# Low part of the gate weights on GpSimd, and the decay product ahead of the state addition, in a Mamba-2 mixer kernel

### What does this kernel compute?

```python
proj = einsum('bsd,od->bso', rms_normed(x), in_proj_w)
gate, hBC, dt = proj[..., :8192], proj[..., 8192:18432], proj[..., 18432:]   # 128 heads of 64
hBC = silu(causal_conv(hBC, conv_w, conv_b))        # hid 8192, B 8 x 128, C 8 x 128
dt = softplus(dt + dt_bias); A = -exp(A_log)
hid_dt = hid * dt                                   # in chunks of 128 tokens
Y_diag = einsum(C . B * L, hid_dt)                  # L = exp(segsum(A dt)), lower triangle
states = einsum(B, exp(A_cs[-1] - A_cs), hid_dt)    # "hid decayed to the end of its chunk"
Y_off  = einsum(C, states of former chunks, exp(A_cs))
y = Y_diag + Y_off + D * hid
yg = y * silu(gate)
out = residual + rmsnorm_by_group(yg) * gnorm_w @ out_proj_w.T
```

### What does the change do?

In every tile but the very first, the low part of the gate weights is made by GpSimd, behind the masked rows, and no longer by VectorE at the start of its tile. GpSimd adds the state part of the former tile behind the decay product of this tile, and no longer ahead of it.

```diff
 VectorE, tile():
-                if not opening:
-                    lo(raw_g, WTg, wtg_hi, t + 1, wtg_lo)
                 if end or last:
                     share_lo(g, 0, 0)
                     share_lo(g, 1, 0)
...
 GpSimd, tile():
                     causal_rows(t, 0)
                     causal_rows(t, 1)
+                    first_lo(raw_g, WTg, wtg_hi, t + 1, wtg_lo)
                 else:
                     for i in range(2):
                         pool.wait_ge(free_sem(f"dctok{i}"), ONCE[f"dctok{i}"][2] + 1)
-                if not first:
-                    state_part(pool, t - 1, s - 1)
                 for b in range(NB):
...
                     pool.tensor_tensor(by_head(XD[:, b]), by_head(HC[:, ch]),
                                        dck[:, ch, bass.ds(2 * t, 2)].unsqueeze(3).to_broadcast([P, NCH - 1, 2, HP]),
                                        ALU.mult).then_inc(xd_ok, 1)
                 if not first:
+                    state_part(pool, t - 1, s - 1)
                     gated(pool, t - 1, s - 1, False)
                 if not first:
                     squared(t - 1, s - 1, g)
```

### What did one profiled run look like?

The page is one execution under the profiler, slowest core; times in us unless marked ns, Lnnn a source line. Parts: engine busy times, 40 slices in busy tenths (PEclk is TensorE's granted clock), DMA queues, the critical chain, the costliest instruction groups (busy, mean ns, idle before and its releaser), DMA issues.

```text
span 1611.2 us, 36064 instructions
## 1 busy us (share of the span) xinstructions
PE 1594.2 (99%) x9722; PEld 1343.4 (83%) x9722; DVE 1219.7 (76%) x2334; ACT 1114.8 (69%) x2180; POOL 857.4 (53%) x560
## 2 busy tenths in 40 slices
PE   9999999999999999999999999999999999999998
PEld 7888888888888888888888888888888888888876
DVE  7988856888578874888658885688857887488865
ACT  6988826886288853888348882688628885388933
POOL 3177732777147760677407773277714776067820
PEclk9999999999999999999999999999999999999999
DMA  3354403352034320444014430244203442054301
GB/s 112 105 161 126 122 13 95 121 155 74 14 115 146 120 62 16 153 130 142 16 62 145 131 118 13 95 120 150 78 13 120 141 120 62 14 157 131 107 15 52
DMA packets 71996, 154.86 MB, mean 96 GB/s; under 512 B 8960, under 2 KB 25472, under 8 KB 71936
## 3 DMA queue, kind: packets, MB, share of 16 engines
q1 hardware_dynamic: 71936, 154.22, 30.5%
HBM read 151.57 MB, written 2.62 MB: 96 GB/s over the span
## 4 chain that ended last, share of the span: by engine, by line
PE 94%; ACT 2%; DVE 2%; issue 1%; POOL 0%; DMA 0%; POOLq 0%; DVEq 0%; ACTq 0%
PE psP L457 47%; PE psD L751 21%; PE psD L688 7%; PE psX L695 6%; PE psX L653 5%; PE psX L632 3%; PE psR L465 1%; PE psP L479 1%; PE psX L772 0%; PE psX L472 0%; DVE bn_st L1210 0%; PE psX L712 0%; PE psR L443 0%; PE psD L507 0%; ACT scores L1040 0%
## 5 line engine op out<-in xcount | busy, mean ns | idle before, releaser
L457 PE MATMUL psP<-hT_hi,wt_hid 128*128 128x512 f32 x1008 | 344.5, 403 | 0.0
L457 PE MATMUL psP<-hT_hi,wt_gate 128*128 128x512 f32 x1024 | 332.0, 395 | 0.1
L751 PE MATMUL psD<-wo_hi,yg_split 128*128 128x512 f32 x1024 | 327.0, 394 | 0.0
L1040 ACT ACTIVATE scores<-scores,neg_cs_tok 128x128 f32<-128x128 f32 x1024 | 318.9, 389 | 0.8
L1307 DVE SCALAR_TENSOR_TENSOR hidT<-psP,conv_w,hidT 128x511 f32<-128x511 f32 x378 | 282.9, 748 | 33.8 <-ACT hidT L819 8.4
L1696 POOL TENSOR_SCALAR_AFFINE_SELECT scores<-cs_rows 128x1024 f32<-128x1024 f32 x128 | 148.0, 1178 | 246.8 <-PE psD L688 197.5
L1013 ACT ACTIVATE yg_split<-yg 128x512 fp32r<-128x512 f32 x128 | 80.0, 631 | 279.0 <-PE psD L751 224.5
L1730 POOL TENSOR_TENSOR hid_dt_decay<-hid_dt,decay_tok 128x384 f32<-128x384 f32 x128 | 104.2, 836 | 284.6 <-DVE hid_dt L1471 246.2
L751 PEld LDWEIGHTS psD<-wo_hi,yg_split 128*128 128x128 f32 x1024 | 193.0, 188 | 41.4 <-DVE yg_split L1435 1.2
L457 PEld LDWEIGHTS psP<-hT_hi,wt_gate 128*128 128x128 f32 x1024 | 192.5, 188 | 38.3 <-issue 0.3
L457 PEld LDWEIGHTS psP<-hT_hi,wt_hid 128*128 128x128 f32 x1008 | 189.5, 188 | 37.3
(11 more groups left out here) (215 smaller groups left out, 2824.4 us busy)
## 6 DMA issues: line engine op xcount, KB each, us to landing
cs_rows<-running_sums SPq DMA_DIRECT2D x128, 512.0 KB, 5.2
decay_rows<-running_sums SPq DMA_DIRECT2D x128, 192.0 KB, 3.4
raw_hid<-in_in_proj_t SPq DMA_DIRECT2D x66, 256.0 KB, 2.7
raw_gate<-in_in_proj_t SPq DMA_DIRECT2D x64, 256.0 KB, 5.4
wo_raw<-in_out_proj_t SPq DMA_DIRECT2D x64, 256.0 KB, 3.0
residual<-in_x SPq DMA_DIRECT2D x4, 512.0 KB, 5.1
raw_b<-in_in_proj_t SPq DMA_DIRECT2D x8, 256.0 KB, 2.6
raw_c<-in_in_proj_t SPq DMA_DIRECT2D x8, 256.0 KB, 2.8
```

What stands on the lines that cost most here:

```text
L457: last = pe.matmul(dst, w, h[:, a, cols], start=(n == 0), stop=(n == 3 * KD - 1))
L751: mm = pe.matmul(psD[:, m % 2], y, w[:, kt], start=(hf == 0 and n == 0), stop=(hf == 1 and n == 11))
L1040: last_i = act.activation(LM[:, h, b, c], LM[:, h, b, c], ACT.Exp, bias=nct[:, k, bass.ds(2 * t + h, 1)])
```

### How fast was the old version?

| | before |
|---|---|
| median of 3 runs | 1613.03 us (1611.68 to 1613.5) |
| profiled execution: its own time / its span | 1612.98 us / 1611.2 us |
| granted TensorE clock | 0.998 |
| busy: TensorE / VectorE / ScalarE / GpSimd | 99% / 76% / 69% / 53% |
| chain that ended last | TensorE 94%, ScalarE 2%, VectorE 2%, issue 1%, GpSimd 0% |

### What did the forecast say?

TensorE was taken as the bound, busy for 1594.2 of 1611.2 us. The sum was 1613.0 + 0.0 (middle tiles) + 1.0 (last tile) = 1614.0 us, range 1611.8 to 1619.0.

### What happened to the run time?

The kernel now needs 0.65% more time.

| | before | changed |
|---|---|---|
| median | 1612.97 us (4 runs) | 1623.63 us (4 runs, 1622.89 to 1624.37) |
| ratio, 95% interval | | 1.0065, 1.0052 to 1.0077 |
| span of the profiled execution | 1611.2 us | 1621.0 us |

The account below looks back on a forecast made before the run.

Parts of the forecast that it names:

- VectorE's relief is worth nothing: Every tile: VectorE loses one subtraction, but it isn't the bound, so this was given nothing.
- The subtraction fits ahead of the decay product, which keeps its start: Middle tile, GpSimd: the 1.29 us subtraction fits between the select's end (about 466.0) and the decay product's start (469.14).
- So a middle tile costs nothing, by a thin margin: Middle tile: square sum ends at about 479.7, not 477.65, still before the next select at 480.27; cost 0.0 us.
- The 0.6 us of GpSimd's idle time: Middle tile: what is left of GpSimd's 2.62 us idle before the next select, after the state addition's 2.00 us shift.
- would still be absorbed ahead of TensorE: Middle tiles: most of a 0.7 us overrun by a stretched square sum was thought not to reach TensorE.
- The last tile, 0.5 to 1.5 us: Last tile, paid once: later gated product ahead of ScalarE's first gate SiLU, and gate weights TensorE wants at once; 1.0 summed.
- The way to slower that I named: Square sum stretched beside busy VectorE overruns by 0.7 us; 34 us over 48 middle tiles, 1648 us; slower by over 0.2%: 0.15.

### Why was the prediction wrong?

The kernel took 10.7 us more (ratio 1.0065, 1.0052 to 1.0077); the forecast was no measurable change, 1614.0 us. The main cause is the later state addition: behind the decay product it moves GpSimd's square sum to a place where VectorE's subtraction for the hid weights runs, and the delay passes to GpSimd's select, ScalarE, VectorE's convolution and TensorE. With the square sum halved, so that it ended ahead of that subtraction, the kernel took 1614.10 us instead of 1623.63.

- **VectorE's relief is worth nothing: right.** With only the subtraction for the gate weights moved from VectorE to GpSimd, and a group's last tile left alone, the kernel took 1614.54 us beside 1613.79 (ratio 1.0001).
- **The subtraction fits ahead of the decay product, which keeps its start: right in the middle tiles.** It took 1.29 us, and GpSimd then still waited 1.60 us for VectorE. With the subtraction alone moved in every tile, though, the kernel took 1623.86 us, with 9.4 us of the loss at the seven groups' ends and 1.2 in the last tile. There GpSimd's subtraction and state addition, in a row, stretched VectorE's pair of subtractions for the low parts of yg from 1.28 to 4.02 us, and the decay product came late. The new order avoids the worst of that, as it puts the state addition behind.
- **"So a middle tile costs nothing, by a thin margin": this step failed, and it is the main cause.** The 0.6 us of GpSimd's idle time that were to be left ahead of its select were there (0.55 measured) and the select started on time. I asked only whether GpSimd's work fits into its own idle time, and not what VectorE runs beside the place it moves to. The square sum, 2 us later, lies over the start of VectorE's subtraction for the hid weights (0.68 us became 1.01). This pushes VectorE's output-weight subtraction 0.33 us further into GpSimd's select (the pair 2.34 us became 2.66). ScalarE's exponentials, the convolution and TensorE's gate product follow, each 0.3 us later. 23 of the 53 steps from tile to tile inside the groups grew from 16.63 to about 16.92 us; the 53 together took 6.96 us more. With the order alone changed the kernel took 1623.38 us; with the changed kernel's square sum halved, so that it ended ahead of the hid subtraction, 1614.10 us. With the output-weight subtraction taken out of the select's way, all steps inside the groups were 16.63 us again though the hid subtraction still took 1.01 us (that kernel took 1625.18 us, as the moved instruction cost 11.3 us at the groups' ends, in exchange for the 2.3 there).
- **That a slip of GpSimd "would still be absorbed ahead of TensorE": failed too.** TensorE's gate product, which overwrites what the convolution reads, started 2.71 us behind the convolution's start before the change and 2.68 us when it waited for it. So in these tiles the chain had 0.03 us to spare, in a kernel whose profile shows no such wait.
- **The groups' ends, which the sum left out**, cost 2.30 us in seven: the same stretched hid subtraction delays VectorE's addition of the diagonal part, for which the output projection waits (0.2 to 0.3 us in six of the seven). With half the square sum these ends were back at 74.6 to 74.9 us.
- **The last tile, 0.5 to 1.5 us: the path was right, the size a little too large.** From its transposes on it took 0.42 us more. TensorE waited 0.39 us for the gate weights' low part, and ScalarE's first gate SiLU, behind GpSimd's gated product, started 9.37 us behind the tile's transposes instead of 7.80. But TensorE's wait of 0.69 us for the decay product, which comes earlier, is gone, and that pays for part of it. The step into this tile took another 0.35 us, by the path of the middle tiles.
- **The way to slower that I named** had the square sum itself stretched beside VectorE, and so overrun the select. It stayed at 2.39 us. GpSimd was first and VectorE paid.

The Trainium skill's page "SBUF — State Buffer", section "Who interferes with whom", has the rule for this: a VectorE instruction with two SBUF inputs contends with a GpSimd instruction that reads SBUF, and the order of issue decides which of them is blocked. The trace agrees: both ways occur here, VectorE held by the square sum (0.68 to 1.01 us) and GpSimd's select held by VectorE (2.34 to 2.66 us for the pair), and the convolution's instructions, which read PSUM and SBUF, stayed at 0.73 to 0.75 us throughout.

### What carries over to other kernels?

When work moves in time on GpSimd, look up what VectorE executes at the new place: an instruction with two SBUF inputs there will be held or will hold, even if both engines have idle time. A bound engine at 99% doesn't show how much slack the others have ahead of it; measure the distance between the same instruction of successive tiles, and between a producer's start and the consumer's, before calling a margin safe. Two parts of a change that each cost 10 us can cost 10 us together, so a part is not innocent because the whole is no worse than the other part.

### What did the runs show of the hardware?

Waits of 0.3 us of TensorE didn't appear as idle time: busy time rose by 8.6 us of 9.8, with the same instructions, because a row's length (1.50 us for the twelve chunk-state products, in both kernels) reaches past the point where the next starts when nothing holds it (1.25 us on). The page "Perfetto Trace Analysis" of the Trainium skill, section "Tensor Engine Instruction (MATMUL, LD_WEIGHTS)", says that these ends are estimated from the instruction's size, and this case bears it out: the row is as long where the next product started 1.55 us on. Holding is not in proportion to the work: 2.28 us of state addition behind 1.29 us of subtraction added 2.7 us to two VectorE instructions of 0.68 us. With the subtraction for the output weights out of the way, a pair of selects took 2.14 us, so the select of the kernel before was already held for 0.2 us in most middle tiles; with that gone the steps were no shorter, 16.63 us.

Differences of about 1 us between single executions need care. Some 65 us ahead of the end TensorE waits 3.77 us for ScalarE, and the granted clock mostly fell to 0.5 (the lower of its two levels, 1.2 of 2.4 GHz) 2 to 5 us after that wait began: for 3.41 us in the kernel before and in the changed one, for 6.83 us with the subtraction moved inside the groups alone, and not there with half the square sum. From the end of that wait to TensorE's last output product the four took 46.75, 46.70, 47.85 and 45.13 us.
